# Second attention: products of two constant tiles ahead of some of the maxima

## What was changed

Ahead of every maximum that the planned list leaves with little TensorE work beside it (under 3.2 us of MAX, S and PV steps, counted at 2400 columns in a microsecond, in the 3.4 us around it), one product of the 128x128 identity with a constant tile of 128x512, both bf16, is written to the bank that the maximum then overwrites. Ahead of the very first maximum 48 such products are written. They stand behind the wait for the bank, and the 48 ahead of the wait for the stacked queries and keys. No result reads them.

```diff
-    return [item for _, item in sorted(timed, key=lambda x: x[0])]
+    timed.sort(key=lambda x: x[0])
+    return [item for _, item in timed], lonely_maxima1(timed)
+
+WARM_FIRST1 = 48
+
+def lonely_maxima1(timed):
+    window, least, clock = 3.4, 3.2, 2400.0
+
+    def load(item):
+        if item[0] == "MAX":
+            return max_keys1(*item[3:]) / clock
+        if item[0] in ("S", "PV"):
+            return 4 * (QB - first_col(*STEPS1[item[1]][2:])) / clock
+        return 0.0
+
+    lonely = set()
+    for at, item in timed:
+        if item[0] == "MAX" and sum(load(other) for t, other in timed if abs(t - at) < window / 2) < least:
+            lonely.add(item)
+    return lonely
...
-    order = attention1_order()
+    order, lonely = attention1_order()
...
+    whole = halves[:].rearrange("p a c n -> p (a c n)")
...
                     h, qt, kb = step[2:]
                     g, qb = BLOCKS1[n]
+                    if n == 0 and place[step] == 0:
+                        for _ in range(WARM_FIRST1):
+                            nc.tensor.matmul(bank, ident_bf[:], whole, start=True, stop=True)
                     if n % NB == 0:
                         pe.wait_ge(stacks.k_loaded[g % 2], Stacks1.PER_LOAD * (g // 2 + 1))
                         pe.wait_ge(stacks.q_loaded[g], Stacks1.PER_LOAD)
...
+                    if step in lonely:
+                        nc.tensor.matmul(bank, ident_bf[:], whole, start=True, stop=True)
                     last = nc.tensor.matmul(bank[:, 0:keys], q_stack[r, g % 2, pair, qt * P:(qt + 1) * P],
                                             k_stack[r, g % 2, pair, kb * QB:kb * QB + keys], start=True, stop=not diagonal)
```

More of the change, by code:

```diff
@@ L1509, in attention1_order, with attention1_block @@
                 timed.append((at + 0.02, ("LOAD", n // NB + 2)))
-    return [item for _, item in sorted(timed, key=lambda x: x[0])]
-def attention1_block(nc, stacks, v_all, halves, context, ident):
-    order = attention1_order()
+    timed.sort(key=lambda x: x[0])
[14 more added lines that the diff above has]
+    return lonely
+def attention1_block(nc, stacks, v_all, halves, context, ident, ident_bf):
+    order, lonely = attention1_order()
     place, _ = number_steps(order, {"MAX": "AUX", "MROW": "AUX", "ZTURN": "AUX"})
@@ L1792, in attention1_phase @@
         project1_block(nc, w.qkv, qk_dram, stacks, v_all, halves, ident_bf, mask_q, h_hi, h_lo)
-        attention1_block(nc, stacks, v_all, halves, context, ident)
+        attention1_block(nc, stacks, v_all, halves, context, ident, ident_bf)
         output1_block(nc, w.wo, w.bias, context, x, ident, h_hi, h_lo, stats, first_loads)
```

## The computation

```python
def _L1_attn_ref(x, Wq, Wk, Wv, Wo, bo):
    ...
    scores = jnp.einsum('bhqd,bhkd->bhqk', q, k)
    causal = jnp.tril(jnp.ones((s, s), dtype=bool))
    scores = jnp.where(causal, scores, -jnp.inf)
    scale = 1.0 / np.sqrt(HD).astype(np.float32)
    attn = jax.nn.softmax(scores * scale, axis=-1)
    ctx = jnp.einsum('bhqk,bhkd->bqhd', attn, v).reshape(b, s, D)
    return ctx @ Wo + bo
```

## Baseline

| | before |
|---|---|
| time, median of 3 (us) | 2827.41 (2823.86 to 2830.79) |
| profiled execution (us) | 2824.43 |
| its span (us) | 2822.7 |
| PE busy (share of the span) | 2579.4 (91%) |
| DVE busy | 2019.1 (72%) |
| ACT busy | 1555.6 (55%) |
| POOL busy | 1077.7 (38%) |

### Profiler output for the unedited kernel

How to read it: one execution, slowest core, us unless ns; L and a number is a source line. 1 busy time by engine, 2 the same in 40 slices (tenths; PEclk the granted TensorE clock), 3 DMA queues, 4 the chain that set the end, 5 groups by cost and what they waited for, 6 DMA issues and landing times. The chain is left out here.

```text
span 2822.7 us, 57360 instructions
## 1 busy us (share of the span) xinstructions
PE 2579.4 (91%) x20200; PEld 1649.8 (58%) x20200; DVE 2019.1 (72%) x3770; ACT 1555.6 (55%) x2791; POOL 1077.7 (38%) x1013
## 2 busy tenths in 40 slices
PE   6899999999999999999949999778988898899999
PEld 6577677776777777677735556642222223466665
DVE  5767787677786867777766998547777774775544
ACT  3466666666675666666735666323556466543322
POOL 1345545455554545545626887310010002420000
PEclk7999999999999999999968999876889799999999
DMA  3000000000000000000000000020000000332211
GB/s 105 10 2 7 12 7 11 8 1 12 7 11 8 11 3 7 12 7 11 2 28 21 16 24 1 20 105 1 2 23 24 1 1 24 118 117 68 64 64 50
DMA packets 33472, 72.29 MB, mean 26 GB/s; under 512 B 7257, under 2 KB 11481, under 8 KB 33177
## 3 DMA queue, kind: packets, MB, share of 16 engines
q1 hardware_dynamic: 31960, 67.66, 7.3%
q0 software_dynamic: 1216, 0.79, 0.1%
HBM read 61.55 MB, written 6.68 MB: 24 GB/s over the span
## 5 line engine op out<-in xcount | busy, mean ns | idle before, releaser
L539 POOL TENSOR_TENSOR a_p_lo<-a_p,a_p_hi 128x512 f16<-128x512 f32 (+3 forms) x640 | 650.2, 1023 | 657.7 <-ACT a_p_hi L693 654.6
L768 DVE TENSOR_TENSOR a_s<-a_ps_s,a_neg_rows 128x512 f32<-128x512 f32 (+3 forms) x640 | 386.8, 605 | 150.1 <-PE a_ps_s L613 100.4
L692 ACT ACTIVATE a_p<-a_s 128x512 f32<-128x512 f32 (+3 forms) x640 | 359.9, 562 | 210.1 <-DVE a_s L768 209.3
L1669 DVE TENSOR_REDUCE a_partial<-a_ps_m 128x1 f32<-128x512 f32 (+3 forms) x640 | 349.0, 604 | 103.2 <-PE a_ps_m L1593 61.9
L626 PE MATMUL a_ps_z<-a_v_hi,a_p_hi 128*128 128x129 f16 x2176 | 398.6, 221 | 3.4 <-DVE a_zn L778 3.4
L628 PE MATMUL a_ps_z<-a_v_hi,a_p_lo 128*128 128x129 f16 x2176 | 397.3, 220 | 0.0
L627 PE MATMUL a_ps_z<-a_v_lo,a_p_hi 128*128 128x128 f16 x2176 | 396.7, 219 | 0.0
L1650 ACT ACTIVATE a_p<-a_ps_s 128x1024 f32<-128x1024 f32 (+3 forms) x320 | 268.1, 894 | 222.7 <-PE a_ps_s L1620 221.7
L742 DVE TENSOR_REDUCE a_partial<-a_ps_aux 128x1 f32<-128x512 f32 (+3 forms) x640 | 361.0, 601 | 0.0
L693 ACT ACTIVATE a_p_hi<-a_s 128x512 f16<-128x512 f32 (+3 forms) x640 | 354.0, 553 | 0.0
L626 PEld LDWEIGHTS a_ps_z<-a_v_hi,a_p_hi 128*128 128x128 f16 x2176 | 212.5, 98 | 52.7 <-issue 17.5
(11 more groups left out here) (354 smaller groups left out, 6046.6 us busy)
## 6 DMA issues: line engine op xcount, KB each, us to landing
w_stage<-in_f_chunks SPq DMA_DIRECT2D x25, 384.0 KB, 3.3
f_cw<-cw SPq DMA_DIRECT2D x32, 256.0 KB, 3.2
wa_stage_odd<-in_w_odd SPq DMA_DIRECT2D x10, 640.0 KB, 3.9
w_stage<-in_f_experts SPq DMA_DIRECT2D x8, 512.0 KB, 3.6
f_cw<-cw SPq DMA_DIRECT2D x16, 224.0 KB, 3.0
wa_stage_even<-in_w_even SPq DMA_DIRECT2D x9, 384.0 KB, 3.0
set_wmod<-in_wmod SPq DMA_DIRECT2D x2, 1536.0 KB, 9.1
f_cw<-cw SPq DMA_DIRECT2D x16, 192.0 KB, 2.8
```

Source lines behind the costliest of these rows:

```text
L539: nc.gpsimd.tensor_tensor(p_lo[:, u % PR, c:QB], p32[:, u % EB, c:QB], p_hi[:, u % PR, c:QB], ALU.subtract).then_inc(p_lo_ready, 1)
L692: nc.scalar.activation(p32[:, u % EB, c:QB], s32[:, u % SR, c:QB], ACT.Exp, scale=scale)
L768: nc.vector.tensor_tensor(s32[:, u % SR, c:QB], ps_s[:, u % SB, c:QB], neg_rows[:, h % 2, qb * QB + c:(qb + 1) * QB], ALU.add).then_inc(s_ ...
L1669: nc.vector.tensor_reduce(partial[:, h % 2, h // 2, qt % TPB, kb:kb + 1], ps_m[:, place[step] % AB, 0:max_keys1(qt, kb)], AX_X, ALU.max).t ...
```

## On the chip

Change in run time: +1.3%.

| | before | after |
|---|---|---|
| time, median (us) | 2826.56 (4 runs, 2823.86 to 2830.79) | 2865.27 (4 runs, 2853.73 to 2868.46) |
| span of the profiled execution (us) | 2822.7 | 2862.5 |
| mean granted clock of TensorE | 0.935 | 0.967 |

The ratio is 1.0128, 95% interval [1.0097, 1.0159]: slower by 1.3%, some 36 us (the medians lie 38.7 us apart), against 11 us faster in the forecast.

The account below looks back on a forecast made before the run. VectorE's reductions were taken to carry the second attention, held back by TensorE in low-clock stretches. Costs of 14 and 2 us less 27 regained gave -11 us: 2816 us, range 2790 to 2842.

Parts of the forecast that it names:

- The step that failed: Second attention's lone maxima: some 200 products hide, 0.47 us under VectorE's 0.683; only narrow diagonal maxima lose, about 2 us.
- The 48 products: Ahead of the second attention's first maximum: all 48 lie on the path, ten at low clock, costing 14 us.
- What comes back: Second attention at full clock: three low stretches regain 15 us of wall time, smaller dips 12 more; 27 us in all.
- The way to the other side: Second attention: clock does not hold between products, the 48 cost 22 us, only 8 come back, 2842 us; slower 0.27.

## Looking back

### Why the prediction was wrong

The measured outcome, 1.3% slower, has one main cause: the added products are work for TensorE that VectorE's reductions do not hide. The 48 ahead of the first maximum moved the first reduction back by 12.5 us; behind it, the steps from one reduction to the next grew by 26.5 us where a product stands ahead of the maximum (21.4 us on the diagonal, 5.1 off it) and shrank by 1.1 us elsewhere, with the clock risen. That TensorE has no room left is shown by doubling the 334 products: at a clock that stayed full, it cost 62.9 us more, 0.19 us for each, nearly all of the 0.21 us that the second one takes of TensorE.

- **The step that failed**: it said that a maximum and its product fit in 0.47 us of TensorE under VectorE's 0.683 us, so that the single products cost 2 us in all. Both times and the count were off. There are 334 products, not some 200. A maximum of 512 keys and its product took 0.64 us at the full clock (starts at 1905.55 and 1906.19 us), and 0.73 us with the masks of the diagonal (1903.37 to 1904.10). VectorE's mean of 0.683 us holds an overlap with the next reduction: before the change maxima, and the reductions that they waited for, started 0.60 us apart. On the diagonal, where the reduction of 128 keys takes 0.29 us, the pair took 0.56 us. So off the diagonal the product nearly fits (0.64 against 0.60 us), and on it it does not: the 230 steps with a product that were back to back before, under 0.65 us each, grew by 5.7 us on 120 maxima off the diagonal and by 18.4 us on 110 on it.
- **Why a product takes 0.32 us and not 0.24**: two products over the whole array in a row start 0.21 us apart, but from a product to a maximum of 48 rows it is 0.32 us, and the weights of the maxima waited 78.7 us in all for nothing that the profile shows, three times the 26.0 us of before. With products of 128 columns in place of 512 that step was 0.16 us, so some 0.11 us of it does not go with the columns. And a product over the whole array shares its time with no maximum (333 of the 334 steps from one to its maximum were 0.31 or 0.32 us): taken on half of the rows, a product started together with a maximum in the other half (both at 1911.73 us), and the 230 steps grew by 10 us in place of 24. The Trainium skill, page TensorEngine Tiling (Array Packing), section Key Properties, says that changing the way the array is divided drains TensorE; the step of 0.32 us against 0.21 agrees. That the drain alone makes the difference no run shows.
- **The 48 products**: forecast at 14 us on the path; the first single product started 13.2 us behind the first of the 48 (1881.71 to 1894.87 us), and with the 48 alone the first block took 12.5 us longer and the kernel 18 us (ratio 1.0064, interval 1.0043 to 1.0086). That step held.
- **What comes back**: the forecast said 27 us, on the ground that a low clock holds the reductions back. The clock did come up, to 1.00 in nearly every stretch. Where reductions had been back to back, a low clock had cost them nothing: maxima of 512 keys with masks started 0.60 us apart at a clock of 0.50 as well. It had cost where a reduction waited: 42 steps of 0.65 us or more whose granted clock was at most 0.75 before shrank by 24 us, near the forecast. But 117 such steps with a higher clock before grew by 25 us, and the steps under 0.65 us by 24 us. These are sums over one profiled execution of each kernel. So it was the price that was mis-sized, not the return: 2 us forecast, against some 49.
- **The way to the other side** that the forecast named, a clock that does not hold, is not what happened: with both parts the clock held. It is what happens with less. Without the 48, the 334 ran at a clock of 0.50 until 1920 us and the kernel took 2866.97 us; with products of 128 columns the clock fell to 0.50 where maxima are alone, and it took 2886.89 us; with products on half of the rows, without the 48, it stayed at 0.50 to 0.84 at the start, and the kernel took 2852.53 us.

My first explanation behind the result, that the loss sits in the maxima on the diagonal, foretold 2820 to 2830 us for products only ahead of the 188 maxima off the diagonal, without the 48. That kernel took 2851.55 us, with 96.0 us of VectorE idle ahead of maxima of 512 keys against 70.8 before. So the forecast fell; but the clock was low there in several stretches, and the steps up to those maxima grew by 28.4 us, against 5.1 in the change. For the change itself the explanation holds behind the first 48.

Open: what the full clock would give if it cost nothing, since every kernel here paid for it in TensorE's time; how the 0.11 us of a product's step is shared between drain and weight load; and why the 48 alone cost 7.8 us more in the last eight blocks.

### What to carry to other kernels

A product that only holds the clock is paid at the step that it takes between its neighbours, to be read from starts in the timeline and not from its columns, and it is free only if the engine beside it is slower than both together. Before adding such work, check what bounds the stretch, and whether it lost anything by the clock: here the maxima alone kept their 0.60 us at half the clock too, and the slow steps lay elsewhere. The cheap test is to double it: the clock here stayed as it was, and the difference is the price of the second product. That is a bound for the first from above, since what the slower engine hides of the first it no longer hides of the second: off the diagonal back-to-back steps grew from 0.58 to 0.63 us with one product and to 0.82 with two.

### What the runs showed of the hardware

TensorE's clock cannot be told from its busy share in the trace. With the single products alone it was granted 0.50 for 20 us in which TensorE was busy for 19.53, after an idle time of 17.9 us and maxima and products in turn; behind 48 products of the whole array in a row it was 1.00 from 1900 us on with the same turns. Once full it held through turns of a maximum and a product of 512 columns, and did not hold through the same turns with 128 columns (0.56, then 0.50 from 1920 to 1960 us).

A mean duration in the profile is no distance between starts: reductions of 512 keys had a mean of 0.683 us and started 0.60 us apart. A product over the whole array and a maximum of 48 rows follow each other at 0.32 us (512 columns) or 0.16 us (128), while a product on half of the rows and a maximum in the other half started together (both at 1911.73 us).
